# Butterfly weight rows: spread by matmuls, or laid out in DRAM and loaded to all partitions

**Profile.** How to read it: one execution, slowest core, us unless ns; L and a number is a source line. 1 busy time by engine, 2 the same in 40 slices (tenths; PEclk the granted TensorE clock), 3 DMA queues, 4 the chain that set the end, 5 groups by cost and what they waited for, 6 DMA issues and landing times.

```text
span 143.2 us, 2493 instructions
## 1 busy us (share of the span) xinstructions
PE 127.2 (89%) x744; PEld 98.5 (69%) x744; DVE 99.8 (70%) x343; ACT 97.1 (68%) x194; POOL 99.3 (69%) x143
## 2 busy tenths in 40 slices
PE   0498999999996949675999999999999999999991
PEld 0366897876895839565765955985995775855690
DVE  3687996899999999996799599939931990010011
ACT  1334997987897939788749598487789287635500
POOL 7696548669986999998999999978769392000000
PEclk9999999999999999996899999999999999999999
DMA  4994002052000000000000010010020101020011
GB/s 149 280 324 102 13 12 81 5 148 75 0 0 5 0 2 0 0 0 0 0 5 0 0 73 5 2 73 2 0 76 2 73 0 73 0 78 0 0 73 73
DMA packets 7324, 6.46 MB, mean 45 GB/s; under 512 B 2654, under 2 KB 4876, under 8 KB 7312
## 3 DMA queue, kind: packets, MB, share of 16 engines
q1 hardware_dynamic: 6728, 5.98, 13.5%
q10 hardware_dynamic: 584, 0.33, 0.7%
HBM read 4.21 MB, written 2.11 MB: 44 GB/s over the span
## 4 chain that ended last, share of the span: by engine, by line
PE 64%; DVE 20%; issue 5%; ACT 4%; POOL 4%; POOLq 0%; DVEq 0%; ACTq 0%
PE bank L1325 18%; PE bank L1307 16%; PE bank L1187 5%; PE bank L1287 5%; PE bank L1252 3%; DVE qk L897 3%; PE bank L1231 2%; DVE qn L924 2%; PE bank L1199 2%; PE bank L1295 2%; PE bank L1279 2%; PE bank L1176 2%; DVE x L953 2%; DVE bn L940 2%; DVE f L1059 2%
## 5 line engine op out<-in xcount | busy, mean ns | idle before, releaser
L1325 PEld LDWEIGHTS bank<-w_down_g,act 128*128 128x128 f32 x256 | 30.4, 192 | 5.2 <-issue 4.5
L1325 PE MATMUL bank<-w_down_g,act 128*128 128x128 f32 x256 | 32.3, 278 | 0.0
L1307 PE MATMUL bank<-h3T,w_up 128*128 128x512 f32 x64 | 29.8, 593 | 0.0
L694 ACT ACTIVATE act<-bank,b_up 128x512 f32<-128x512 f32 x32 | 21.3, 685 | 10.1 <-PE bank L1307 10.1
L968 DVE TENSOR_TENSOR x<-bank,x 128x512 f32<-128x512 f32 x8 | 5.5, 689 | 27.8 <-PE bank L1325 27.8
L1307 PEld LDWEIGHTS bank<-h3T,w_up 128*128 128x128 f32 x64 | 11.1, 191 | 8.6 <-issue 8.0
L675 ACT ACTIVATE n<-x,nb,rs 128x128 f32<-128x128 f32 x32 | 13.2, 485 | 3.0 <-POOL nb L464 2.9
L663 ACT ACTIVATE nh<-hs,nb,rs 128x128 f32<-128x128 f32 x32 | 13.0, 486 | 0.8 <-POOL nb L456 0.8
L413 POOL TENSOR_TENSOR n<-n,rep 128x512 f32<-128x512 f32 x8 | 11.1, 1385 | 1.6 <-PE bank L1199 1.6
L1187 PE MATMUL bank<-wp,hT 128*128 128x256 f32 x48 | 12.2, 384 | 0.0
L1287 PE MATMUL bank<-m_mat,qT 128*128 128x128 f32 x64 | 9.7, 299 | 2.3 <-ACT qT L657 2.3
(11 more groups left out here) (153 smaller groups left out, 263.8 us busy)
## 6 DMA issues: line engine op xcount, KB each, us to landing
x<-L_attn_input_tensor_dram SPq DMA_DIRECT2D x8, 256.0 KB, 6.0
out_dram<-x SPq DMA_DIRECT2D x8, 256.0 KB, 2.0
rep<-rows_dram SPq DMA_DIRECT2D x4, 192.0 KB, 3.4
wmod_s<-in_L_wmod_dram SPq DMA_DIRECT2D x1, 256.0 KB, 3.8
q<-in_L_ffn_W_exp_dram SPq DMA_DIRECT2D x1, 256.0 KB, 2.8
wcon_s<-in_L_ffn_W_con_dram SPq DMA_DIRECT2D x1, 256.0 KB, 2.6
wmod_s<-in_L_wmod_dram ACTq DMA_DIRECT2D x1, 128.0 KB, 3.5
q<-in_L_attn_Wq_dram ACTq DMA_DIRECT2D x1, 64.0 KB, 2.8
```

What stands on the lines that cost most here:

```text
L694: sc_e.activation(act[:, g % 2, c, :], bank[2 + u % 3][:, :], ACT.Gelu, bias=b_up[:, c:c + 1]).then_inc(gelu_done, 1)
L1307: pe.matmul(bank[2 + u % 3][:, :], w_up[:, c, :], h3T[:, g % 2, :], start=True, stop=True).then_inc(up_mm, 1)
L1325: ins = pe.matmul(to[:, t * P:(t + 1) * P], act[:, g % 2, c, t * P:(t + 1) * P], w_down_g[:, g // 2, c, :], start=False, stop=(c == CH - 1 ...
```

**Timings so far.**

- median of 3 runs: 147.65 us (147.33 to 147.83)
- profiled execution, its time: 145.15 us
- profiled execution, its span: 143.2 us
- PE busy: 127.2 us (89%)
- DVE busy: 99.8 us (70%)
- ACT busy: 97.1 us (68%)
- POOL busy: 99.3 us (69%)
- DMA: 7324 packets, 6.46 MB
- TensorE's mean granted clock: 0.988

**Task.**

```python
mod = (silu(c) @ wmod)                       # six vectors of 128 for each batch: sa, ca, ga, sb, cb, gb
h = layernorm(x) * (1 + ca) + sa
q, k, v = h @ Wq.T + bq, h @ Wk.T + bk, h @ Wv.T + bv          # 16 heads of 8
q, k = elu(q) + 1, elu(k) + 1
ctx = q (k^T v) / (q . (sum(k) + 1e-6))                        # linear attention
x = x + ga * (layernorm(ctx @ Wd.T + bd + h) * gamma + beta)
h = layernorm(x) * (1 + cb) + sb
h = butterfly(h @ W_exp + b_exp, up_weights)                   # 512 wide, nine stages
h = butterfly(gelu(h + up_bias), down_weights)
x = x + gb * (h @ W_con + b_con + down_bias)
```

**Change tried.** The selectors, the spreads and their bank are gone. SyncE copies each butterfly's stages 2 to 8 from DRAM to a DRAM tensor `turned`, in which the two shifted copies of each row stand one after the other; then it loads each stage from there to all 128 partitions of `raw`, with repeated rows, and VectorE's products read `raw`. The loads of Wq, Wk and Wv move from ScalarE's queue to SyncE's, ahead of the second group of x; a few matmuls on the identity (`warm`) are put at the head of TensorE's work; and the order of the calls is new on all engines. The diff, cut to its core (the orders as far as they bear on the first half):

```diff
-TRANSPOSES = ("n0 n1 w n2 n3 r n4 d q0 q1 n5 n6 n7 q2 b q3 q4 f0 f1 q5 f2 q6 f3 q7 f4 f5 f6 f7").split()
+TRANSPOSES = ("n0 n1 n2 w n3 n4 r q0 n5 q1 n6 n7 d q2 b q3 f0 f1 q4 q5 f2 q6 f3 q7 f4 f5 f6 f7").split()
...
+    turned = nc.dram_tensor("turned", [2, SMALL, 4 * HID], F32)
...
-        def chosen(t):
-            n = 2 ** (t + 1)
-            return bank[7][:, 0:512] if t == NS - 1 else bank[7][:, n - 8:2 * n - 8]
+        def chosen(i, t):
+            n = 4 * 2 ** t
+            return raw[:, i, n:2 * n].rearrange("p (m i) -> p m i", i=2)[:, :, 0]
...
-            def weights(i, w):
+            def turn(i, w):
                 sp.dma_start(raw[:, i, 0:16].rearrange("p (t n) -> p t n", t=2),
                              bass.AP(tensor=w.tensor, offset=w.offset,
-                                     ap=[[8, P], [2 * HID, 2], [1, 8]])).then_inc(raw_in[i], 16)
+                                     ap=[[8, P], [2 * HID, 2], [1, 8]])).then_inc(low_in[i], 16)
                 for t in range(2, NS):
                     n = 4 * 2 ** t
-                    sp.dma_start(raw[0:2 ** (9 - t), i, n:2 * n - 1],
+                    sp.dma_start(bass.AP(tensor=turned, offset=(SMALL * i + t - 2) * 4 * HID,
+                                         ap=[[2 * n, 2 ** (8 - t)], [n, 2], [1, n - 1]]),
                                  bass.AP(tensor=w.tensor, offset=w.offset + t * HID * 2,
-                                         ap=[[n, 2 ** (8 - t)], [1, 2], [1, n - 1]])).then_inc(raw_in[i], 16)
+                                         ap=[[n, 2 ** (8 - t)], [1, 2], [1, n - 1]])).then_inc(turned_out[i], 16)
+
+            def weights(i):
+                sp.wait_ge(turned_out[i], 16 * SMALL)
+                for t in range(2, NS):
+                    n = 4 * 2 ** t
+                    sp.dma_start(raw[:, i, n:2 * n - 1],
+                                 bass.AP(tensor=turned, offset=(SMALL * i + t - 2) * 4 * HID,
+                                         ap=[[n, 2 ** (9 - t)], [0, 2 ** (t - 2)], [1, n - 1]])).then_inc(raw_in[i], 16)
 
             load_x(0)
-            load_x(1)
+            for i, w in enumerate((Wq, Wk, Wv)):
+                sp.dma_start(w_raw[:, i, :], w).then_inc(wqkv_in, 16)
             for i, v in enumerate((bq, bk, bv)):
                 sp.dma_start(brow[:, i, :], v.rearrange("(a d) -> a d", a=1)).then_inc(brow_in, 16)
+            load_x(1)
...
-            weights(0, up_w)
-            weights(1, down_w)
+            turn(0, up_w)
+            turn(1, down_w)
             sp.dma_start(wcon_s[:, :, :], W_con.rearrange("(p c) d -> p c d", c=CH)).then_inc(wcon_in, 16)
             sp.dma_start(upb_col[:, :], up_bias.rearrange("(p c) -> p c", c=CH)).then_inc(upb_in, 16)
+            weights(0)
+            weights(1)
...
         def _(sc_e):
             sc_e.dma_start(c4[:, :], c_in).then_inc(c_ld, 16)
             sc_e.dma_start(wmod_s[:, 0:2 * D], wmod[:, 0:2 * D]).then_inc(wmod_a_in, 16)
-            for i, w in enumerate((Wq, Wk, Wv)):
-                sc_e.dma_start(w_raw[:, i, :], w).then_inc(wqkv_in, 16)
             sc_e.preload_act_table(ACT.Exp)
...
             def product_low(i):
-                dve.wait_ge(sel_mm[i], 1)
+                dve.wait_ge(raw_in[i], 16 * SMALL)
...
             def product_top(i, to):
-                dve.wait_ge(sel8_mm[i], 1)
...
-            def pick():
-
-                dve.wait_ge(id_ready, 1)
-                for t in range(3, NS):
...
-            def spread_low(i):
...
-            def spread_top(i):
...
+            def warm(n):
+                if n == 0:
+                    pe.wait_ge(id_ready, 1)
+                for i in range((2, 3, 1)[n]):
+                    pe.matmul(bank[3][:, 0:P], ident[:, :], ident[:, :], start=True, stop=True)
```

More of the change, by code:

```diff
@@ L181, in adaln_block_kernel @@
         brow_in = sem("brow_in")
+        low_in = [sem(f"low_in{i}") for i in range(2)]
+        turned_out = [sem(f"turned_out{i}") for i in range(2)]
         raw_in = [sem(f"raw_in{i}") for i in range(2)]
@@ L224, in adaln_block_kernel @@
         d_ready = sem("d_ready")
-        sel_mm = [sem(f"sel_mm{i}") for i in range(2)]
-        sel8_mm = [sem(f"sel8_mm{i}") for i in range(2)]
         prod_step = [sem(f"prod_step{i}") for i in range(2)]
@@ L319, in product @@
                 return eng.tensor_copy(prod[:, i, 256:264].rearrange("p (o l) -> p o l", o=2),
-                                       chosen(2).rearrange("p (l o) -> p o l", o=2))
+                                       chosen(i, 2).rearrange("p (l o) -> p o l", o=2))
             n = 2 ** t
@@ L518, in mix1 @@
                     pool.wait_ge(q0_ready, 1)
-                    pool.wait_ge(raw_in[1], RAW)
+                    pool.wait_ge(low_in[1], 16)
                 pool.tensor_tensor(to[:, :, :].rearrange("p (i l) d -> p i l d", i=2),
@@ L546, in _ @@
             input_scale(2)
-            input_scale(3)
+            bias_one()
             scale1(1)
@@ L550, in _ @@
             scale1(3)
+            input_scale(3)
             columns()
-            scale1(4)
+            attention_diagonal()
             scale_r(0)
-            attention_diagonal()
+            scale_r(1)
             divisor(0)
             divisor(1)
-            scale_r(1)
+            scale1(4)
+            scale_r(2)
             add_beta(0)
@@ L560, in _ @@
             add_beta(2)
-            add_beta(3)
[L562 to L566, removed]
+            scale2(0)
+            scale_r(3)
+            divisor(2)
+            scale2(1)
+            divisor(3)
+            gated(0)
+            gated(1)
+            divisor(4)
+            divisor(5)
+            add_beta(3)
+            scale3(0)
             mix1(0, q1)
-            gated(0)
-            scale2(1)
+            scale3(1)
             mix1(1, q2)
@@ L572, in _ @@
             mix0(0, q1)
-            scale3(0)
-            gated(1)
-            scale_r(4)
[L576 to L584, removed]
+            mix0(1, q2)
+            scale2(2)
+            mixed0()
+            gate_w_down(0)
+            gated(2)
+            scale2(3)
+            scale_r(4)
+            scale3(2)
+            gated(3)
+            add_beta(4)
             scale2(4)
-            scale3(2)
-            gate_w_down(1)
-            gated(3)
+            scale_r(5)
             divisor(6)
             divisor(7)
-            scale_r(5)
-            add_beta(4)
+            gate_w_down(1)
             scale3(3)
-            scale_r(6)
-            gate_w_down(2)
+            add_beta(5)
             gated(4)
             scale2(5)
-            add_beta(5)
-            gated(5)
+            scale_r(6)
             scale_r(7)
             scale3(4)
+            gated(5)
+            scale2(6)
             scale3(5)
-            scale2(6)
+            add_beta(6)
+            gate_w_down(2)
+            gated(6)
             scale2(7)
-            gated(6)
-            add_beta(6)
+            scale3(6)
+            gated(7)
             add_beta(7)
-            gated(7)
-            scale3(6)
+            scale3(7)
             gate_w_down(3)
-            scale3(7)
         @block.scalar
@@ L744, in _ @@
             tanh_c()
+            save_wT()
             save_biases()
             norm1(0, 2)
-            save_wT()
             norm1(1, 2)
@@ L754, in _ @@
             exps(0)
+            norm1(3, 0)
+            save_wdT()
+            clamp(1, 0)
+            clamp(1, 1)
+            save_n1T(2)
+            exps(1)
             save_first()
-            norm1(3, 0)
-            clamp(1, 0)
-            save_n1T(2)
             save_n1T(3)
-            clamp(1, 1)
-            exps(1)
             norm1(4, 0)
+            clamp(2, 0)
+            clamp(2, 1)
+            save_g(0)
+            exps(2)
+            save_n1T(4)
             save_rows()
@@ L764, in _ @@
             norm1(5, 0)
[L765 to L770, removed]
             clamp(3, 0)
             clamp(3, 1)
+            save_m(0)
+            save_qT(0)
             exps(3)
-            save_m(0)
-            save_rT()
-            save_qT(0)
+            save_n1T(5)
             norm1(6, 0)
+            save_qT(1)
             clamp(4, 0)
             clamp(4, 1)
-            save_qT(1)
@@ L781, in _ @@
-            save_q0()
+            norm1(7, 0)
             exps(4)
             save_g(1)
-            norm1(7, 0)
-            save_n1T(5)
             save_n1T(6)
+            clamp(5, 0)
+            save_n1T(7)
+            clamp(5, 1)
+            exps(5)
+            clamp(6, 0)
             norm2(0)
-            clamp(5, 0)
-            clamp(5, 1)
+            norm2(1)
+            save_g(2)
             save_m(1)
[L791 to L794, removed]
@@ L795, in _ @@
-            clamp(6, 0)
             clamp(6, 1)
             exps(6)
-            save_g(2)
-            save_w_up()
-            norm3(0)
+            save_rT()
+            save_qT(2)
+            save_up_bias()
```

(295 more changed lines are left out.)

14 lines of the change are left out of this document (3 added, 11 removed).

**Outcome.** Slower: a run takes 13.7% more time than it did.

| | before | changed |
|---|---|---|
| median | 147.52 us (4 runs, 147.33 to 147.83) | 165.51 us (4 runs, 164.81 to 167.46) |
| ratio, 95% interval | | 1.1366 (1.1314 to 1.1419) |
| profiled execution: time, span | 145.15, 143.2 us | 167.46 (the slowest of the 4), 165.4 us |
| PE busy | 127.2 us | 132.1 us |
| first up product starts | 70.5 us | 92.3 us |

What follows compares the result with a forecast made beforehand. TensorE, then VectorE, were taken to bound the first half, and TensorE the rest from the first up product. An earlier start, 4.5 us gained less 1.3 us, about 3 us, gave 144.6 us, range 141.6 to 148.4.

Steps and rivals of the forecast that it cites:

- the rows land at about 34 us: DMA queue: three earlier weight loads, then fourteen issues of about 0.62 us; rows land near where VectorE asks for them.
- some 5 us later: DMA queue: the modulation rows, queued behind the butterfly loads, come some 5 us later; GpSimd's order moved to suit.
- I put the start [of the first up product] near 66 us: End of the first half: first up product starts near 66 us instead of 70.64, 4.5 us gained less 1.3 us.
- the selector products, some 5.7 us: TensorE, chain of waits between 20 and 31 us: the spreads' work, about 5.7 us, goes away but doesn't pass whole.
- products stay: VectorE, first half: it loses only the six selector copies at the start; its products stay.
- From the first up product TensorE is full: From 70.64 us to the end TensorE is full, 10.00 of 10 us from 100 to 110.
- The attention work of 1.3 us: TensorE: attention(4) and q_transposes(4), some 1.3 us, move behind up(0,0), set against the earlier start.
- The rival named in the forecast: Late butterfly products push q0, mixes and gate_w_down(0) beyond 75 us; TensorE waits 5 us more: about 150 us; slower 0.19.

**Why the prediction was wrong.**

The forecast was 144.6 us, faster than the 147.5 us before; measured were 165.5 us.

**Main cause.** The loads from the DRAM tensor to all partitions ran on a few DMA engines. Stages 7 and 8 are most of the 2 MB, and their sources begin with 4 and 2 distinct rows, each followed by its repeats; while stage 8 landed, the DMA share was 0.13, about 2 of 16 engines, at some 50 GB/s. The loads took from 22.9 to 57 us, VectorE waited 17.2 us for them, and a store of 6 KB with the modulation rows, stuck behind them, took 16.9 us to land; GpSimd waited 23.6 us for those rows. This is shown: with these loads issued one per distinct row, the same bytes moved at 246 GB/s, the store landed in 3.4 us, and the kernel took 147.98 us against 145.80 (ratio 1.017, where the change as it stood had 1.137). So all but 1.7 of the 13.7% lost came back.

**The step that failed: "the rows land at about 34 us".** The forecast counted issues, 0.62 us each, and took the landing to follow the last issue. The median issue did cost 0.6 us, but the fourteen took 17.3 us together and not 8.7. What it left out was the transfer itself: it neither worked out the bytes, 2 MB, nor asked how many engines carry a load of that shape. The rows were there at 43.4 and 57.0 us. The modulation rows did come "some 5 us later", at 62.4 us, but behind that late landing: 23 us after the 39 us that the forecast comes to.

**The second step that failed: "I put the start [of the first up product] near 66 us".** It started at 92.3 us. Most of that is the loads, but not all. With the loads cut to two that carry the same values to every partition, neither VectorE nor GpSimd waited for them; still the first up product came at 73.0 us, against 70.5 before, and the kernel took 1.016 of the time before. So taking the selector products, some 5.7 us, off TensorE did not bring that start forward. The forecast also let VectorE's "products stay" as they were, at no cost. With both operands in SBUF five of them took 1.84 us (run with split loads) instead of 1.42, and 3.86 us in the run with two loads, where GpSimd's products ran beside them; four mixes took 4.00 us there, against 1.13 us with split loads. Both places lie on the chain of waits of the run with two loads and took 4.9 us more than with split loads; the start came 2.5 us later than before. The last butterfly product for the up weights ended at 56.5 us, where it had ended at 43.3 us before, with VectorE 9.64 of 10 us busy from 50 to 60 and TensorE idle for 4.2 us of it; from 59 to 67 us TensorE then worked at a granted clock of 0.59. What of the later start comes from the new order, what from VectorE's operands now lying in SBUF, and what from the clock was not taken apart by a run and stays open.

**What held.** From the first up product TensorE is full but for its last few microseconds: the stretch took 72.7 us before, 73.1 in the changed kernel and in the run with split loads. The attention work of 1.3 us did move behind it, but the new order also moved another step of TensorE (`sums(7)`, 0.9 us) ahead of it, which the forecast left out; so 0.4 us show.

**The rival named in the forecast** (late products push the mixes and the down weights, so that TensorE waits) pointed the right way, but its size was 5 us and the measured wait some 22 us, from first up product to first up product.

**The cure by order.** With the loads still narrow but behind the modulation rows, the kernel took 172.8 us; with them split and the second butterfly behind the rows, 151.1 us (1.041). In one queue, with that many loads, one or the other came late in each order that was tried.

**What to carry to other kernels.**

For every load, look at what its access pattern begins with as well as at its bytes: a source that began with 2 rows and repeated them further in kept about 2 of the 16 DMA engines busy (a share of 0.13), and a small transfer behind it in the same queue waited too. Work taken off a busy engine pays only if that engine, in that stretch, is what the next stage waits for; follow the chain up to the start of the saturated stretch and ask which engine ends last there. When an operand moves from PSUM to SBUF, see what the other engines that read SBUF do at that time.

**What the runs showed of the hardware that was not expected.**

- Many reads of one short row are slow. With 128 partitions reading the same row of 60 to 508 bytes, the DMA engines moved 14 GB/s at a share of 0.07 from 24 to 28 us (which loads were in flight is inferred from the order of the issues); the same kind of load of one row of 8124 bytes ran at 364 GB/s at a share of 0.93.
- VectorE's instructions with two SBUF inputs stretch beside GpSimd's products: five butterfly products took 3.86 us instead of 1.84, four mixes 4.00 us instead of 1.13. The Trainium skill, page "SBUF — State Buffer", section "Who interferes with whom", states that a VectorE instruction with two SBUF inputs contends with a GpSimd instruction that reads SBUF, over a port pair that is an exclusive lock; the trace agrees in both places, and two of the five products took 1.22 and 1.24 us, about as long as one of GpSimd's (1.27 us). Before, the products took one input from PSUM, and five of them took 1.42 us.
- Issues get longer while earlier loads of the same queue are still under way: SyncE's last issues of the narrow loads took up to 2.77 us, against 0.6 us; the two loads that replaced them in another run took 0.43 us each. That a full queue is the reason is an inference.
